# The attention stage's sixteen samples as straight code, in place of a loop over two samples a turn

**Profile.** The page is one execution under the profiler, slowest core; times in us unless marked ns, Lnnn a source line. Parts: engine busy times, 40 slices in busy tenths (PEclk is TensorE's granted clock), DMA queues, the critical chain, the costliest instruction groups (busy, mean ns, idle before and its releaser), DMA issues. The chain is left out here.

```text
span 3245.7 us, 61236 instructions
## 1 busy us (share of the span) xinstructions
PE 2641.1 (81%) x17584; PEld 2066.7 (64%) x17584; DVE 1497.2 (46%) x4199; ACT 1177.9 (36%) x2996; POOL 1123.5 (35%) x1180
## 2 busy tenths in 40 slices
PE   1899999999999789843555999689997648999977
PEld 1566666666666578732334888466665636999955
DVE  2567766676676400384111333376663722333333
ACT  0455555554555322211112666311211322444411
POOL 1323322332233000104774222576651165222265
PEclk9789988997899799855667999799999568999978
DMA  4654554465455053121222433211110311111123
GB/s 100 143 113 99 135 119 95 101 136 106 105 110 103 16 200 139 58 70 50 65 65 68 119 118 118 77 50 38 40 34 8 93 53 53 49 51 51 51 59 96
DMA packets 170651, 272.09 MB, mean 84 GB/s; under 512 B 36946, under 2 KB 142653, under 8 KB 165269
## 3 DMA queue, kind: packets, MB, share of 16 engines
q1 hardware_dynamic: 142806, 221.79, 27.1%
q0 software_dynamic: 27648, 47.90, 5.2%
HBM read 161.66 MB, written 107.84 MB: 83 GB/s over the span
## 5 line engine op out<-in xcount | busy, mean ns | idle before, releaser
L604 ACT ACTIVATE a_P<-a_S,a_nmax 108x171 f32<-108x171 f32 (+1 forms) x576 | 191.2, 388 | 101.7 <-DVE a_nmax L596 99.3
L596 DVE TENSOR_REDUCE a_nmax<-a_S 108x2 f32<-108x342 f32 (+1 forms) x288 | 131.7, 464 | 196.9 <-PE a_S L584 196.4
L2092 POOL DMA_INDIRECT h_rows<-e_ys,h_pst x192 | 196.3, 1022 | 57.4 <-issue 56.5
L1669 POOL DMA_INDIRECT e_xs<-e0s_xst,e0s_pst x192 | 189.4, 986 | 64.4 <-issue 64.4
L447 PE MATMUL a_A<-a_xnT,a_w_qk 96*96 96x324 f32 x512 | 164.0, 467 | 9.4 <-DVE a_q2T L547 7.4
L1884 POOL COPY e1x_w2b<-e_w 128x576 f32 x88 | 72.0, 818 | 283.5 <-PE e1x_y L1914 268.7
L402 POOL TENSOR_TENSOR a_rstd<-a_spread_v,a_half 108x6 f32<-108x6 f32 x16 | 21.3, 1334 | 417.1 <-DVE a_spread_v L396 417.1
L626 ACT COPY a_PT<-a_T 108x342 f32<-108x342 f32 (+1 forms) x288 | 118.2, 411 | 112.8 <-PE a_T L613 66.7
L339 DVE TENSOR_REDUCE a_pooled<-a_xin 84x14 f32<-84x896 f32 x128 | 136.6, 1072 | 15.0 <-DMA a_xin<-x 15.0
L1884 POOL COPY e0x_w2b<-e_w 128x192 f32 x177 | 61.4, 347 | 236.3 <-PE e0x_y L1914 234.9
L1907 DVE TENSOR_TENSOR e1x_hid<-e1x_gate,e1x_silu 128x384 f32<-128x384 f32 x88 | 49.1, 557 | 203.6 <-PE e1x_gate L1894 203.6
(11 more groups left out here) (384 smaller groups left out, 6722.1 us busy)
## 6 DMA issues: line engine op xcount, KB each, us to landing
a_xin<-x SPq DMA_DIRECT2D x32, 1176.0 KB
a_stack<-a_parts_dram SPq DMA_DIRECT2D x224, 121.5 KB, 4.2
a_parts_dram<-a_parts SPq DMA_DIRECT2D x64, 364.5 KB, 3.5
e_xs<-m_zeros SPq DMA_DIRECT2D x16, 1062.0 KB, 5.3
e0x_xb<-e_xs SPq DMA_DIRECT2D x177, 96.0 KB, 1.9
e_ys<-e0x_yo SPq DMA_DIRECT2D x177, 96.0 KB, 1.6
a_stack<-a_parts_dram SPq DMA_DIRECT2D x32, 364.5 KB, 6.3
e_xs<-m_zeros SPq DMA_DIRECT2D x16, 528.0 KB, 5.9
```

What stands on the lines that cost most here:

```text
L596: dve.tensor_reduce(nmax[:, u % 3, :], Sb[u % 2][0:TC, 0:2 * w].rearrange("p (e k) -> p e k", e=2), AX.X, ALU.max, negate=True).then_inc(n ...
L604: ins = act.activation(P[u % 3][:, e, KW - w:KW], Sb[u % 2][0:TC, e * w:(e + 1) * w], ACT.Exp, bias=nmax[:, u % 3, e:e + 1])
L1669: pool.indirect_dma_start(out=mx.xs, out_offset=bass.IndirectOffsetOnAxis(ap=pst[p][:, c, k:k + 1], axis=0), in_=xst[p][:, c, :], in_offse ...
L2092: pool.indirect_dma_start(out=rows[:, c, k, :], out_offset=None, in_=mx.ys, in_offset=bass.IndirectOffsetOnAxis(ap=pst[:, c, k:k + 1], axi ...
```

**Timings so far.**

- time, median of 3 runs: 3246.32 us (3245.47 to 3275.02)
- the profiled execution's own time: 3247.45 us
- its span in the trace: 3245.7 us
- instructions: 61236
- TensorE matmul busy, share of the span: 2641.1 us, 81%
- VectorE busy: 1497.2 us, 46%
- ScalarE busy: 1177.9 us, 36%
- GpSimd busy: 1123.5 us, 35%
- queues that carry instructions: 96 packets with 1.57 MB, 101 packets with 0.83 MB

**Computes.**

```python
tokens = concat([_L0_tok_ref(x, channel_weights), txt])     # 16 x 324 x 192
# _L0_attn_ref, 12 heads of width 16, window of 64 keys:
xn = _ln(x, ln1_g, ln1_b)
scores = einsum('bhqe,bhke->bhqk', q, k) * scale            # q, k, v from xn @ attn_qkv_w
scores = where((j > i) | (j <= i - WINDOW), -10000.0, scores)
ao = einsum('bhqk,bhke->bhqe', softmax(scores), v) @ attn_proj_w + attn_proj_b
# a second, linear attention: q2, k2 (elu + 1), v2 from xn @ ssm_qkv_w
num = einsum('blhe,blhef->blhf', q2, cumsum(k2 v2))
den = einsum('blhe,blhe->blh', q2, cumsum(k2))[..., None] + 0.0001
so = _ln((num / den).reshape(B, L, D) @ ssm_out_w + ssm_out_b, ssm_ln_g, ssm_ln_b)
x2 = x + (ao + so) @ out_w + out_b
h = gelu(_ln(x2, lnm_g, lnm_b) @ mlp_w1 + mlp_b1)           # next stage
return x2 + (h @ mlp_w2 + mlp_b2)
# then: mixture of experts, Hyena convolution, mixture of experts
```

**Change tried.**

`iterations` writes all nineteen iterations out, with the sample's number as a constant. The slots, their order, the buffers, the semaphores and their values stay as they are. The register instructions of the loop and the jumps are gone, and every engine's program for the stage has the code of twelve iterations where it had that of two. Other stages are untouched.

```diff
-        FIRST, LAST = 2, B - 2
-
         def iterations(eng, one):
-            for b in range(-2, FIRST):
-                one(eng, b, b % 2)
-            with eng.Fori(0, (LAST - FIRST) // 2) as i:
-                for n in range(2):
-                    one(eng, 2 * i + FIRST + n, (FIRST + n) % 2)
-            for b in range(LAST, B + 1):
+            for b in range(-2, B + 1):
                 one(eng, b, b % 2)
```

**Estimate beforehand.** The prediction took TensorE to bound the attention stage; saving 14 us for the five jumps, with no cost for straight code, gave 3246 - 14 = 3232 us, with a range from 3213 to 3251 us.

**Outcome.** New time over old: 1.0166, so slower.

The changed kernel takes 3310.24 us (median of 4 runs, 3299.26 to 3315.5) against 3249.36 us of the kernel before (3245.47 to 3275.02). The ratio is 1.0166, with a 95% interval from 1.0107 to 1.0225: slower by 1.7%. Every kernel has one trace, of one execution. The mean clock of the whole execution is known for all runs: 0.832 to 0.839 in the changed kernel, 0.849 to 0.860 in the 13 runs of the kernel before in the next set.

A forecast was written before the change was run, and what follows sets the result against it.

The forecast's parts named there:

- TensorE bounds the stage: Attention stage: TensorE is busy for 57.59 us of a 61 us sample; VectorE, the next busiest, has 43.64 us.
- The five jumps cost 14 us net, and the change saves them: Attention loop's jumps back: TensorE stands still 18.3 us in all; removing them was estimated at 12.7 or 14.3 us, taken as 14.
- Straight code costs nothing more, since one written-out sample at the end of the stage took 60 us: Attention stage: fetching code not run twice shows no cost; the written-out sample takes no more than a looped one.
- The way to the other side: three more long stretches at 1.2 GHz, 11 us each, 3265 us: Attention sample boundaries: three more long 1.2 GHz stretches, 11 us each, give 3265 us; chance of over 1% slower 0.08.

**Why the prediction was wrong.**

The forecast was 3232 us, in a range from 3213 to 3251 us, and the kernel took 3310 us. The main cause: with TensorE's program as straight code, its clock stays at 1.2 GHz for about 27 us at the start of nearly every sample, where it mostly stayed there for 10 to 14 us while that program was a loop. Over samples 2 to 13 this is 290 us of low clock in place of 188 us, and the same matmuls kept TensorE busy for 46 us more. With TensorE's program alone put back into the loop of six turns the kernel took 0.9995 times the time of before; with TensorE's program alone as straight code it took 1.0102 times.

- *TensorE bounds the stage.* Right: the busy times of VectorE, ScalarE and GpSimd did not change, and the stage grew with TensorE's.
- *The five jumps cost 14 us net, and the change saves them.* Right in kind, and too large for this pair of executions. The standstills of 3.5 to 3.9 us, 18.3 us in all, are gone, but TensorE's idle time between the starts of samples 2 and 14 fell by 8.9 us only, since its other waits grew. TensorE's loop with one jump in place of five took 0.9904 times the time of before, 31 us less by the ratio (interval 21 to 42 us). That is not the jumps alone: where the profiled execution gained 20.9 us, 8.6 were idle time and 12.3 a higher clock.
- *Straight code costs nothing more, since one written-out sample at the end of the stage took 60 us.* This step failed: the term for straight code was put at nothing, and it measured 46 us between the starts of samples 2 and 14, as busy time of the same matmuls at a lower clock. The written-out sample came after looped samples, with a low stretch of 10 us. The same sample, with the same code, took 67.3 us with a low stretch of 27 us in the changed kernel. One sample says little on a rhythm that builds up: the changed kernel's samples 2 and 3 took 61.5 us as well, sample 4 took 67.5 us, and samples 5 to 13 took 68.3 us. When TensorE's code changes, what it does to the clock must be counted for all twelve samples that change their form.
- *The way to the other side: three more long stretches at 1.2 GHz, 11 us each, 3265 us.* The right quantity with the wrong size and, as far as is known, the wrong reason. It was given as a side chance, and it was the outcome. Ten of the twelve samples got low stretches of 24 to 27 us, where two of the kernel before were that long or longer. The forecast tied it to how busy TensorE is around a sample's start, which the change alters at the jumps. But five standstills as long as the jumps', put into straight code, left the time at 1.024 times that of before, and a loop with a single jump had low stretches of 10 or 14 us in eleven of its twelve samples.

The Trainium skill, "TensorE: Matmul & The Clock Gate", section "HAM oscillation — how this bites in real kernels", blames lost clock on gaps in TensorE's work and advises to keep it fed. For the fall the traces agree in kind: each fall lies within 3 us of a wait of 0.5 to 0.9 us or in a jump's standstill. For the change they don't: taking the five gaps out lowered the mean clock of the stage from 0.87 to 0.82. The Trainium skill's section "The HAM clock gate (the "warmup" mystery)" on the same page gives 2.4 GHz to a busy TensorE. In the changed kernel it was busy for 13.66 of 13.66 us, as the profile counts it with modelled ends of matmuls, and stayed at 1.2 GHz.

What of the looped code does it is narrowed down and not settled. It isn't the jumps or their idle time: with one jump in place of five the clock was as high, in the samples ahead of the jump too. Five standstills of a jump's length in straight code made the kernel slower, and thirteen left it at the time of the changed kernel, with a higher clock in most executions that paid for the added idle time. Five short jumps in straight code, of 0.21 to 0.23 us each, left 328 us of low clock, and three of four executions took 3316 to 3326 us. The fourth took 3258 us at a mean clock of 0.854, so the form of the code makes the low clock likely and not certain. It isn't the count of sequencer instructions either: 60 more semaphore instructions a sample left the kernel at 1.017 times the time of before. What all kernels with TensorE's program in the loop share, and none with it as straight code has, are the register instructions among the matmuls, which also carry waits that straight code has as semaphore instructions of their own (14 of these a sample in looped code, 45 in straight). The trace shows one sign of it: over the looped samples TensorE waits 14 times for ScalarE's copy before a transpose, in straight code 26 times, 0.24 us each. That this fine timing is what the clock responds to is argued, not shown. A kernel with the waits carried as in the loop but without register instructions wasn't tried.

**What to carry to other kernels.**

Where TensorE bounds a stage that sits at the edge of its clock's two levels, compare the granted clock of each repetition before and after a change of the code's form, not only the idle time that the change takes away. The order and number of matmuls can be the same, and the clock still costs more than the jumps did: here 46 us of busy time against 9 us of idle time that their removal gave back. To be rid of jumps, a longer loop body (here six samples a turn in TensorE's program, with the other engines' programs written out) was the better way, at 0.9904 times the time of before.

**What the runs showed of the hardware.**

- A rhythm can hold itself: in the changed kernel each sample from 5 on starts 0.24 us after the clock's fall, has 27.3 us at 1.2 GHz and takes 68.27 us, and the next one starts at the same distance. The kernel with one jump repeated another one with the same matmuls: samples of 62.0, 61.2 and 61.2 us, with 14, 10 and 10 us at 1.2 GHz, 6.3 to 7.1 us a sample shorter.
- A jump back of TensorE's program costs a standstill of 3.5 to 3.9 us in front of the next matmul, and about 3 us of the sample's time (64.5 against 61.2 to 62.0 us in the kernel with one jump). The jump of a loop with one instruction in its body took 0.21 to 0.23 us and no time of the sample's.
- Twelve samples of straight code on five engines in place of two did not move more bytes through the instruction queues (2.00 against 2.40 MB).
